# One-key attention in a decoder kernel: token rows turned by plain transposes and read with a stride, result turns one step later

## The chip, the cores and the metric

One Trainium2 chip, one core. The metric is device time of one execution of the whole program in microseconds (us). The program is a decoder of six stages, run one after the other; the change touches the fifth.

## What is computed

The input x has 32 samples of 128 tokens with 256 features, and a context of the same shape. Each stage normalises x, computes, and adds to x. The fifth stage is attention with 16 query heads and one key and value head:

```
qp = (q @ Wq + bq).reshape(B, H, S, hd)          # B=32, H=16, S=128, hd=16; q is the normalised x
kp = k @ Wk + bk                                 # k = v = the context
vp = v @ Wv + bv
att = softmax(einsum('bhsd,btd->bhst', qp, kp) / sqrt(256))
out = einsum('bhst,btd->bhsd', att, vp).transpose(0, 2, 1, 3).reshape(B, S, D)
x = x + out
```

The reshape cuts a sample's 128 x 256 projection into 16 heads of 8 whole rows each, so a head's 128 queries are 8 tokens by 16 blocks of 16 features.

## The kernel before, in words

x stays in SBUF for the whole program as X, partition = token. The tokens aren't in natural order there: partition p = 8c + r holds token 16r + c (`row_order`, L1810), with c from 0 to 15 and r from 0 to 7. This suits the attention's result, which comes back in that order.

`one_key_attention` (L2330) works through 8 groups of 4 samples. Each engine has one instruction stream, written by a loop over 16 steps per group (`each_step`; the step in a group is u, the group i); `due(i, u, at)` places work that is done once a group, `sample(i, u, lag)` work that is done once a sample, on every fourth step. Engines meet only at semaphores, and each works strictly in its order. A group goes through these parts:

- Front, three groups ahead of its softmax. VectorE takes row statistics (L79, steps 9, 10, 11, 14, combined at 15), GpSimd the power and the normalised rows xn (L3034, steps 3 to 6). TensorE turns the rows, so that features lie on partitions, into the PSUM tile pP, half (128 features) by half at steps 9 and 10 (`turn_rows`, L2531). ScalarE copies each half as float16 (xh, L2936, steps 11 and 12), VectorE writes the float16 remainder (xl, L2729, steps 13 and 14). TensorE then projects queries (L2513 and L2518, `project_q`, steps 15 and 0), keys (step 3) and values (step 4).
- `turn_rows` in the kernel before is a full float32 matmul of xn with a permutation matrix, natural, loaded from memory. It turns the rows and brings the tokens into natural order at once.
- Queries take a trip through memory to be cut up (q_Q, m_bounce).
- Measure, 13 units ahead of the softmax: for each unit (4 of the 16 blocks of 16 queries, one sample; 16 units a group) TensorE makes trial scores in pS (L2575), VectorE takes their maximum (L2692). Twice a group the maxima are turned (L2582), negated (L2699, steps 4 and 12) and sent by two small DMAs into Q (L2478, `place_maxima`), where `score` reads them from step 8 and step 0 on.
- Softmax: `score` (L2596) makes one unit in pE, ScalarE takes the exponential (L2962). `score` of unit n waits for the exponential of n - 2; a measure waits for the maximum two places back.
- Result: at steps 1, 5, 9, 13 `weigh` (L2606) multiplies the four units of a sample with values; at 2, 6, 10, 14 ScalarE copies the result (`keep`, L2968); `unturn` (L2615), four TensorE transposes, waits for this copy at steps 3, 7, 11, 15; VectorE divides (`finish`, L2706 and L2710) at 0, 4, 8, 12; GpSimd adds to X (L3048) at 1, 5, 9, 13.

In a step TensorE issues in this order: score, measure, turn of the maxima, weigh, unturn, turn_rows, project_q, project_k, project_v. VectorE: maximum, negate, finish, statistics, xl, the remainder of the queries, the remainder of the keys. While the last two groups are in the softmax, VectorE and ScalarE do the first routing of the next stage as well (`early`, `early_last`).

Of the kernel before, what the change touches and what calls it, by code (L numbers as in the profile page):

```python
# [9 lines left out]
ALU = mybir.AluOpType  # L10
ACT = mybir.ActivationFunctionType
# [3 lines left out]
P = 128  # L15
DC = D // P
GB = 4
GT = GB * S
NG = B // GB
# [4 lines left out]
NH, HD = 16, 16  # L24
HEAD_ROWS = S // NH
# [1784 lines left out]
def row_order():  # L1810

    import numpy as np
    return np.arange(P).reshape(HEAD_ROWS, HD).T.reshape(-1)


def shape_tables():

    import numpy as np
    f = np.float32
    half = HD // 2  # L1820
    base = (np.arange(0, HD, 2, dtype=f) + f(0.4 * HD)) / f(1.4 * HD)
    powers = (np.arange(-(S // 2), S - S // 2, dtype=f) / f(512.0))[:, None]
    scale = base[None, :] ** powers
    inv = (1.0 / 10000.0 ** (np.arange(half, dtype=f) / half)).astype(f)
    ang = np.arange(S, dtype=f)[:, None] * inv[None, :]
    sin, cos = np.sin(ang), np.cos(ang)
    gammas = (1.0 - np.exp(np.linspace(np.log(1.0 / 32.0), np.log(1.0 / 512.0), NH)).astype(f)).astype(np.float64)
    decay = gammas[:, None] ** (np.arange(S) - S // 2)[None, :]
    row = row_order()

    def feature_rows(t, by_head):
        return (t.T[None].astype(np.float64) * by_head[:, None, :] * (16.0 / 256.0)).reshape(P, S).astype(f)

    d = {"cos_q": feature_rows(cos * scale, decay)[:, row], "sin_q": feature_rows(sin * scale, decay)[:, row],
         "cos_k": feature_rows(cos / scale, 1.0 / decay), "sin_k": feature_rows(sin / scale, 1.0 / decay)}
    d["causal"] = (row[None, :] >= np.arange(S)[:, None]).astype(f)
    d["natural"] = (row[:, None] == np.arange(P)[None, :]).astype(f)
    return {n: np.ascontiguousarray(v) for n, v in d.items()}


# [489 lines left out]
def one_key_attention(nc, sems, X, ident, power, A, ahead):  # L2330
# [6 lines left out]
    KEPT = 3  # L2337
    RING = 8
    QUADS, WIDE_V = 4, 32
    WEIGH_AT, TURN_AT, FINISH_AT, ADD_AT = 2, 4, 5, 6  # L2340
    AHEAD_OF_EXP = UNITS - 3
    KEY_ROWS, SHIFT = 3 * HD, 3 * HD
    VCOL = D + P
# [11 lines left out]
    with ExitStack() as scope:  # L2355
        c = Core(nc, scope, sems, "q_")
# [4 lines left out]
        pP = c.ps("pP", [P, 2, 512])  # L2361
# [6 lines left out]
        s = {n: c.sem(n + "_done") for n in names}  # L2368
# [7 lines left out]
        xn = c.sb("xn", [P, GB, D])  # L2376
        xn_done = c.sem("xn_done")
        xh, xl = (c.sb(n, [P, DC, GT], f16) for n in ("xh", "xl"))
# [3 lines left out]
        bias16 = c.sb("bias16", [ONES + 1, width], f16)  # L2382
        rows = c.sb("bias_rows", [P, width], f16)
        ones = c.sb("ones", [P, GT], f16)
        natural = c.sb("natural", [P, P])
        qhl = [c.sb(f"qhl{i}", [P, 2, DC, GT], f16) for i in range(2)]
        Q = [c.sb(f"Q{i}", [P, SLOTS, GB, S], f16) for i in range(KEPT)]
        K = [c.sb(f"K{i}", [P, GT], f16) for i in range(KEPT)]
# [23 lines left out]
        f = {n: c.sem("f_" + n) for n in "stat summed scaled ve".split()}  # L2412
# [10 lines left out]

        def keys(b):
            return slice(b * S, (b + 1) * S)

        def each_step(run):
            for i in range(-4, NG):
                for u in range(UNITS):
                    run(i, u)  # L2430
# [16 lines left out]
        with nc.Block() as block:  # L2447
            @block.sync
            def _(sp):
                def load_context(g):  # L2450
                    if g >= 2:
                        sp.wait_ge(s["v_projected"], g - 1)
                    for t in range(2):
                        sp.dma_start(flat(ctx[g % 2][t][:]), A["ctx_parts"][t, g]).then_inc(ctx_in[g % 2], 16)
# [27 lines left out]
                sp.dma_start(e_behind[:, :], A["behind_expert"].partition_broadcast(P)).then_inc(e["tables_in"], 16)  # L2482
                for at in (0, ONES):
                    sp.dma_start(bias[at:at + 1, :], A["L1_xattn_b"]).then_inc(s["bias_in"], 16)
                sp.dma_start(natural[:, :], A["natural"]).then_inc(s["bias_in"], 16)
                load_context(0)
                sp.wait_ge(split.low_done, split.count)

# [22 lines left out]
            def _(pe):  # L2511
# [10 lines left out]
                def turn_rows(g, dc):  # L2522
                    if dc == 0:
                        pe.wait_ge(xn_done, GB * (g + 1))
                        if g == 0:
                            pe.wait_ge(s["bias_in"], 48)
                        else:
                            pe.wait_ge(s["kl"], g)
                            pe.wait_ge(s["v"], g)
                    for b in range(GB):  # L2530
                        last = pe.matmul(pP[:, dc, keys(b)], xn[:, b, dc * P:(dc + 1) * P], natural[:, :], start=True,  # L2531
                                         stop=True)
                    last.then_inc(s["turned"], 1)

                def project_q(g, a):
# [62 lines left out]
                def weigh(m):  # L2598
                    g, b = divmod(m, GB)
                    pe.wait_ge(s["exp"], QUADS * (m + 1))  # L2600
                    if b == 0:
                        pe.wait_ge(s["v"], g + 1)
                    if m > 0:
                        pe.wait_ge(s["kept"], m)
                    for q in range(QUADS):
                        last = pe.matmul(pR[q * WIDE_V:(q + 1) * WIDE_V, :], vs[g % KEPT][:, b, :],  # L2606
                                         ex[(m * QUADS + q) % RING][:, :], start=True, stop=True)
                    last.then_inc(s["weighed"], 1)

                def unturn(m):  # L2610
                    pe.wait_ge(s["kept"], m + 1)
                    if m > 0:
                        pe.wait_ge(s["out"], m)
                    for j in range(UNIT):
                        last = pe.transpose(pO[:, j, :, :].rearrange("p q e -> p (q e)"),  # L2615
                                            results[m % 2][:, j * S:(j + 1) * S], ident[:, :])
                    last.then_inc(s["unturned"], 1)
# [63 lines left out]

                each_step(step)
                weigh(NG * GB - 1)
                unturn(NG * GB - 1)

            @block.vector
            def _(dve):
# [38 lines left out]

                def low(g, dc):
                    dve.wait_ge(s["xh"], DC * g + dc + 1)
                    dve.tensor_tensor(xl[:, dc, :], pP[:, dc, :], xh[:, dc, :], ALU.subtract).then_inc(s["xl"], 1)  # L2729

                def step(i, u):
                    n = measured(i, u)
# [190 lines left out]
            def _(act):  # L2923
# [8 lines left out]
                def rows_high(g, dc):  # L2932
                    act.wait_ge(s["turned"], DC * g + dc + 1)
                    if g > 0:
                        act.wait_ge(s["q_projected"], DC * g)
                    act.activation(xh[:, dc, :], pP[:, dc, :], ACT.Copy).then_inc(s["xh"], 1)  # L2936

                def q_high(g, a):
                    act.wait_ge(s["q_projected"], DC * g + a + 1)
# [70 lines left out]

                nc.scalar.preload_act_table(ACT.Exp)
                split.high(act)
                act.wait_ge(s["bias_in"], 48)
                act.wait_ge(s["constant"], 1)
                act.activation(rows[0:1, :], bias[0:1, :], ACT.Copy, scale=SCALE).then_inc(s["bias_high"], 1)
                act.activation(bias16[ONES:ONES + 1, :], bias[ONES:ONES + 1, :], ACT.Copy, scale=SCALE)\
# [579 lines left out]
def layout(inputs):  # L3596
# [32 lines left out]
    d["L0_xattn_Wg"], d["L0_xattn_Wo"] = rows(a["L0_xattn_g_w"].T), rows(a["L0_xattn_out_w"].T)  # L3629
    d["L0_xattn_b"] = np.concatenate([a["L0_xattn_g_b"], a["L0_xattn_out_b"]])[None, :]  # L3630
    d.update(shape_tables())

    at = np.zeros((LD, LD), np.int64)
# [55 lines left out]
```

## Time and profile before

| | |
|---|---|
| median of 3 runs | 1567.81 us (1567.77 to 1571.06) |
| the profiled execution's own time | 1569.54 us |
| its span in the trace | 1567.8 us |
| PE busy (TensorE matmul) | 1260.1 us, 80% |
| DVE busy (VectorE) | 1038.4 us, 66% |
| ACT busy (ScalarE) | 769.9 us, 49% |
| POOL busy (GpSimd) | 555.1 us, 35% |

The one-key stage runs from 1084.5 to 1327 us, 15% of the span. The page's chain of work that ended last names only lines of the last stage, since a stage begins behind a barrier of all engines: whatever the one-key stage gains or loses is passed on whole. PE is matmul, PEld the weight load that goes with it; a matmul's shown duration includes its way through the array, so the time from one start to the next is shorter than the duration.

### The profile page before, as it was taken

How to read it: one execution, taken by the hardware profiler on the slowest of the kernel's cores; microseconds unless marked ns; L12 is line 12 of the kernel's file. 1: busy time of each engine (PE TensorE's matmuls, PEld its weight loads, DVE VectorE, ACT ScalarE, POOL GpSimd, SP SyncE). 2: the span in 40 equal slices, each digit the busy share in tenths (PEclk: the TensorE clock that was granted, in tenths of full speed). 3: DMA queues.
4: the chain of work that ended last, by engine and by line, in shares of the span. 5: the costliest groups of instructions: out<-in, count | busy, mean ns of one | idle time of the engine just before them, and what ended most of it. 6: DMA issues, size and time to landing. Idle time of an engine off the chain costs nothing. (4 is left out here: it accounts for less than half of the span.)

```text
span 1567.8 us, 30936 instructions
## 1 busy us (share of the span) xinstructions
PE 1260.1 (80%) x11215; PEld 933.6 (60%) x11215; DVE 1038.4 (66%) x2015; ACT 769.9 (49%) x1433; POOL 555.1 (35%) x507
## 2 busy tenths in 40 slices
PE   4989578889763449999999927893799985999997
PEld 2666356667652339999999916851455542565664
DVE  5998679887755466666666556455677776667554
ACT  4777446656543324444444414033255556666743
POOL 2223158887862014554455311035343311000000
PEclk9999788888866559999999965555799998999998
DMA  7775386446506412322222163000553520242231
GB/s 268 241 241 217 103 142 115 94 93 93 75 2 263 169 54 68 109 90 92 92 92 92 49 234 123 3 1 16 109 133 61 96 35 4 107 136 77 69 126 28
DMA packets 100045, 165.09 MB, mean 105 GB/s; under 512 B 14902, under 2 KB 63802, under 8 KB 98620
## 3 DMA queue, kind: packets, MB, share of 16 engines
q1 hardware_dynamic: 90876, 138.20, 31.5%
q0 software_dynamic: 8640, 24.65, 5.0%
q8 instruction: 96, 1.57, 0.4%
q14 instruction: 49, 0.40, 0.1%
q10 hardware_dynamic: 384, 0.26, 0.1%
HBM read 110.61 MB, written 52.30 MB: 104 GB/s over the span
## 5 line engine op out<-in xcount | busy, mean ns | idle before, releaser
L1781 POOL TENSOR_TENSOR r_siml<-r_sim,r_simh 128x512 f16<-128x512 f32 x128 | 155.6, 1237 | 33.6 <-ACT r_simh L1692 33.4
L1087 POOL DMA_INDIRECT expert_results<-mt_yout,m_deliver x78 | 77.4, 993 | 149.4 <-ACT mt_yout L1175 137.4
L1692 ACT ACTIVATE r_simh<-r_sim 128x512 f16<-128x512 f32 x128 | 79.9, 627 | 87.4 <-DVE r_sim L1555 80.6
L1120 PE MATMUL mt_pU<-mt_xh,m_w 128*128 128x256 f16 x624 | 116.2, 274 | 1.5 <-DVE mt_xl L1205 1.5
L2962 ACT ACTIVATE q_ex<-q_pE 128x512 f32<-128x512 f32 x128 | 75.7, 600 | 83.8 <-PE q_pE L2596 83.8
L1120 PE MATMUL mt_pV<-mt_xh,m_w 128*128 128x256 f16 x624 | 115.7, 274 | 0.0
L2692 DVE TENSOR_REDUCE q_mx<-q_pS 128x4 f32<-128x512 f32 x128 | 86.8, 686 | 41.7 <-PE q_pS L2575 41.1
L1079 POOL DMA_INDIRECT mt_xin<-token_rows,m_fetch x78 | 86.7, 1112 | 68.2 <-POOLq L778 44.7
L1555 DVE TENSOR_TENSOR r_sim<-r_pS,r_causal 128x512 f32<-128x512 f32 x128 | 87.0, 683 | 34.3 <-PE r_pS L1467 34.0
L1169 ACT ACTIVATE mt_hh<-ahead 128x512 f16<-128x512 f32 x78 | 49.2, 631 | 118.3 <-DVE ahead L1214 118.3
L1131 PE MATMUL mt_pY<-m_w,mt_hh 128*128 x624 | 106.4, 273 | 1.0 <-DVE mt_hl L1219 1.0
L3266 PE MATMUL s_pY<-s_w,s_hh 128*128 128x256 f16 x576 | 99.9, 273 | 8.0 <-DVE s_hl L3486 6.6
L1211 DVE TENSOR_TENSOR ahead<-mt_pU,ahead 128x512 f32<-128x512 f32 x78 | 53.9, 692 | 58.4 <-ACT ahead L1163 58.4
L1219 DVE TENSOR_TENSOR mt_hl<-ahead,mt_hh 128x512 f16<-128x512 f32 x78 | 54.0, 692 | 54.3 <-ACT mt_hh L1169 54.3
L3338 ACT ACTIVATE s_h<-s_pU,s_b 128x512 f32<-128x512 f32 x72 | 49.4, 687 | 81.4 <-PE s_pU L3252 81.3
L3479 DVE TENSOR_TENSOR s_hc<-s_h,s_spread_share 128x512 f32<-128x512 f32 x64 | 44.2, 691 | 65.2 <-ACT s_h L3338 65.2
L1120 PE MATMUL mt_pU<-mt_xl,m_w 128*128 128x256 f16 x312 | 85.6, 274 | 0.0
L1120 PE MATMUL mt_pV<-mt_xl,m_w 128*128 128x256 f16 x312 | 85.4, 274 | 0.0
L1131 PE MATMUL mt_pY<-m_w,mt_hl 128*128 x312 | 85.0, 273 | 0.0
L1163 ACT ACTIVATE ahead<-mt_pU 128x512 f32<-128x512 f32 x78 | 46.6, 597 | 66.4 <-PE mt_pU L1120 66.4
L3266 PE MATMUL s_pY<-s_w,s_hl 128*128 128x256 f16 x288 | 78.5, 273 | 0.0
L1483 PE MATMUL r_pO<-r_v,r_simh 128*128 128x16 f16 x1024 | 56.2, 173 | 23.1 <-DVE r_gate L1578 15.3
(587 smaller groups left out, 3751.1 us busy)
## 6 DMA issues: line engine op xcount, KB each, us to landing
s_spread_share<-shares SPq DMA_DIRECT2D x32, 512.0 KB, 6.2
a_pf<-in_L_ffn_W SPq DMA_DIRECT2D x24, 512.0 KB, 6.1
m_w<-split_w SPq DMA_DIRECT2D x6, 2048.0 KB, 22.0
split_w<-a_ph SPq DMA_DIRECT2D x24, 256.0 KB, 3.8
split_w<-a_pl SPq DMA_DIRECT2D x24, 256.0 KB, 4.1
r_kstack<-k_bounce SPq DMA_DIRECT2D x48, 128.0 KB, 4.1
r_qstack<-q_bounce SPq DMA_DIRECT2D x48, 128.0 KB, 5.3
q_Q<-m_bounce SPq DMA_DIRECT2D x24, 256.0 KB, 7.3
```

The source lines that it names most:

```text
L1079: pool.indirect_dma_start(xin[n % INPUTS][:, a, :], None, rows[:, :], bass.IndirectOffsetOnAxis(ap=fetch[:, at:at + 1], axis=0))\
L1087: pool.indirect_dma_start(results[:, :], bass.IndirectOffsetOnAxis(ap=deliver[:, at:at + 1], axis=0), yout[n % 2][:, a, :], None).then_inc ...
L1120: last = pe.matmul(ps[half][:, j, :], W[x][:, e, dc, cols], (xh, xl)[y][p][:, dc, :], start=(m == 0), stop=(m == len(steps) - 1))
L1131: last = pe.matmul(pY[:, a, :], (hh, hl)[x][half][:, j, a * P:(a + 1) * P], W3[y][:, e, half * HALF + j, :], start=half == 0 and j == 0 an ...
L1219: dve.tensor_tensor(hl[half][:, :, :], h[half][:, :, :], hh[half][:, :, :], ALU.subtract)\
L1483: last = pe.matmul(pO[m % 2][:, b % 2 * D + h * HD:b % 2 * D + (h + 1) * HD], (simh, siml)[x][n % RING][:, j * S:(j + 1) * S], vs[y][g % K ...
L1555: dve.tensor_tensor(sim[n % SIMS][:, :].rearrange("p (h t) -> p h t", t=S), pS[n % 2][:, :].rearrange("p (h t) -> p h t", t=S), repeat(tab ...
L1692: act.activation(simh[n % RING][:, :], sim[n % SIMS][:, :], ACT.Copy).then_inc(s["simh"], 1)
L1781: pool.tensor_tensor(siml[n % RING][:, :], sim[n % SIMS][:, :], simh[n % RING][:, :], ALU.subtract)\
L2692: dve.tensor_reduce(mx[:, at:at + UNIT], pS[n % 2][:, :, :], AX, ALU.max).then_inc(s["taken"], 1)
L2962: act.activation(ex[n % RING][:, :], pE[n % 2][:, :], ACT.Exp, scale=ATT).then_inc(s["exp"], 1)
L3266: last = pe.matmul(pY[:, b, :], (hh, hl)[x][k % RING][:, b * S:(b + 1) * S], W2[y][:, j, :], start=(j == 0 and n == 0 and b % 2 == 0), sto ...
```

## The change

The turn of the rows becomes a transpose against the identity that is already in SBUF, so pP holds the tokens in the order of X. ScalarE and VectorE read pP in natural order through a rearranged view: neighbouring elements of the read lie 8 float32 (32 bytes) apart. What they write is contiguous, as before. The matrix natural, its SBUF tile and its load go away. `unturn`, `finish` and the addition to X come one step later, and the last `unturn` but one moves behind the last `weigh`.

```diff
-    WEIGH_AT, TURN_AT, FINISH_AT, ADD_AT = 2, 4, 5, 6
+    WEIGH_AT, TURN_AT, FINISH_AT, ADD_AT = 2, 5, 6, 7
...
-        natural = c.sb("natural", [P, P])
...
+        def natural(dc):
+            return pP[:, dc, :].rearrange("p (b c r) -> p b r c", c=HD, r=HEAD_ROWS)
+
+        def tokens(t):
+            return t.rearrange("p (b r c) -> p b r c", c=HD, r=HEAD_ROWS)
...
-                sp.dma_start(natural[:, :], A["natural"]).then_inc(s["bias_in"], 16)
...
                 def turn_rows(g, dc):
                     if dc == 0:
                         pe.wait_ge(xn_done, GB * (g + 1))
-                        if g == 0:
-                            pe.wait_ge(s["bias_in"], 48)
-                        else:
+                        if g > 0:
                             pe.wait_ge(s["kl"], g)
                             pe.wait_ge(s["v"], g)
                     for b in range(GB):
-                        last = pe.matmul(pP[:, dc, keys(b)], xn[:, b, dc * P:(dc + 1) * P], natural[:, :], start=True,
-                                         stop=True)
+                        last = pe.transpose(pP[:, dc, keys(b)], xn[:, b, dc * P:(dc + 1) * P], ident[:, :])
...
                 each_step(step)
                 weigh(NG * GB - 1)
+                unturn(NG * GB - 2)
                 unturn(NG * GB - 1)
...
-                    dve.tensor_tensor(xl[:, dc, :], pP[:, dc, :], xh[:, dc, :], ALU.subtract).then_inc(s["xl"], 1)
+                    dve.tensor_tensor(tokens(xl[:, dc, :]), natural(dc), tokens(xh[:, dc, :]), ALU.subtract)\
+                       .then_inc(s["xl"], 1)
...
-                    act.activation(xh[:, dc, :], pP[:, dc, :], ACT.Copy).then_inc(s["xh"], 1)
+                    act.activation(tokens(xh[:, dc, :]), natural(dc), ACT.Copy).then_inc(s["xh"], 1)
...
-                act.wait_ge(s["bias_in"], 48)
+                act.wait_ge(s["bias_in"], 32)
```

## Rows read from the trace of the kernel before

**Rows 1.** Busy us by window: span, PE, PEld, DVE, ACT, POOL (instructions), PE clock, DMA, GB/s.

```profile
1198.70:1222.42 23.72, 21.65 (x200) 12.40 (x196) 18.22 (x43) 13.42 (x26) 9.30 (x10) 1.00 0.42 78
1269.67:1293.00 23.33, 17.26 (x152) 9.05 (x148) 20.34 (x52) 12.71 (x24) 5.36 (x6) 1.00 0.19 21
```

**Rows 2.** Waits from 1198.7 to 1222.42 us: who <- whom, total us, times, longest.

```profile
DVE q_mx L2692 <- PE q_pS L2575: 5.2, 7, 1.7
PEld q_pO L2615 <- ACT q_results L2968: 2.1, 3, 0.7
```

**Rows 3.** Timeline, steps 9 to 16: start us, us, engine, line, operation [idle before <-releaser].

```profile
1198.70 1.16 PE L2531 MATMUL q_pP<-q_natural,q_xn 128*128 128x128 f32 x8
...
1199.69 0.38 PE L2596 MATMUL q_pE<-q_Q,q_K 128*128 128x512 f16 x1
...
1200.13 1.11 PE L2531 MATMUL q_pP<-q_natural,q_xn 128*128 128x128 f32 x8
1200.33 0.69 DVE L2692 TENSOR_REDUCE q_mx<-q_pS 128x4 f32<-128x512 f32 x1 [0.72 <-PE q_pS L2575]
...
1201.52 0.61 PE L2615 MATMUL q_pO<-ident,q_results 128*128 128x128 f32 x4
...
1201.96 0.38 PE L2596 MATMUL q_pE<-q_Q,q_K 128*128 128x512 f16 x1
...
1202.33 0.42 DVE L79 BATCH_NORM_STATS2 q_rs_stat<-X 128x6 f32<-128x256 f32 x1
...
1202.66 0.68 DVE L2692 TENSOR_REDUCE q_mx<-q_pS 128x4 f32<-128x512 f32 x1
...
1203.45 0.23 DVE L2706 RECIPROCAL q_rec<-q_pO 128x16 f32<-128x16 f32 x1
...
1204.06 0.68 DVE L2692 TENSOR_REDUCE q_mx<-q_pS 128x4 f32<-128x512 f32 x1
...
1206.28 0.66 PE L2615 MATMUL q_pO<-ident,q_results 128*128 128x128 f32 x4 [0.51 <-ACT q_results L2968]
1206.31 0.68 DVE L2729 TENSOR_TENSOR q_xl<-q_pP,q_xh 128x512 f16<-128x512 f32 x1
...
1207.04 0.39 PE L2513 MATMUL q_pP<-q_ones,q_bias_rows 128*128 128x512 f16 x1
...
1208.56 0.38 PE L2596 MATMUL q_pE<-q_Q,q_K 128*128 128x512 f16 x1
```

**Rows 4.** Single VectorE lines, whole trace: count, then ns min/median/max.

```profile
L3464 DVE TENSOR_TENSOR sr_left<-first_share,sr_parts x4: 264/269/272, 1333.3 to 1494.3; 128x64 f32<-128x64 f32 x4
...
L3466 DVE TENSOR_TENSOR sr_left<-sr_left,sr_parts x4: 224/226/226, 1333.8 to 1494.9; 128x64 f32<-128x64 f32 x4
```

**Rows 5.** Timeline, second half of the period, columns as in group 3.

```profile
1217.15 1.14 SPq L2478 DMA_DIRECT2D q_Q<-q_mrow  x2
...
1219.09 1.29 DVE L2692 TENSOR_REDUCE q_mx<-q_pS 128x4 f32<-128x512 f32 x2
```

**Rows 6.** The tile q_mrow, whole trace: from issue to landing of its DMAs.

```profile
DMA to landing us min/median/max: 1.7/1.8/3.0
```

**Rows 7.** Start of the stage by windows, columns as in group 1.

```profile
1097.00:1099.00 2.00, 1.78 (x9) 1.49 (x7) 1.02 (x2) 0.78 (x2) 0.00 (x0) 0.53 0.00 0
...
1100.20:1103.20 3.00, 3.00 (x14) 1.28 (x14) 1.29 (x8) 0.60 (x1) 2.10 (x2) 1.00 0.00 0
...
1116.00:1119.30 3.30, 3.30 (x9) 1.21 (x8) 0.69 (x1) 0.60 (x1) 3.17 (x3) 0.50 0.00 0
```

**Rows 8.** Timeline of the start of the stage, TensorE, columns as in group 3.

```profile
1100.20 0.39 PE L2513 MATMUL q_pP<-q_ones,q_bias_rows 128*128 128x512 f16 x1 [1.42 <-DVE q_xl L2729]
...
1113.61 0.61 PE L2513 MATMUL q_pP<-q_ones,q_bias_rows 128*128 128x512 f16 x1 [2.17 <-DVE q_xl L2729]
...
1127.91 1.92 PE L2531 MATMUL q_pP<-q_natural,q_xn 128*128 128x128 f32 x8
```

**Rows 9.** Timeline, end of the stage, columns as in group 3.

```profile
1322.44 0.66 PE L2615 MATMUL q_pO<-ident,q_results 128*128 128x128 f32 x4 [0.96 <-ACT q_results L2968]
```

More of the change, by code:

```diff
@@ L1836, in shape_tables @@
     d["causal"] = (row[None, :] >= np.arange(S)[:, None]).astype(f)
-    d["natural"] = (row[:, None] == np.arange(P)[None, :]).astype(f)
     return {n: np.ascontiguousarray(v) for n, v in d.items()}
```

## The prediction

> **What bounds the kernel now.** I read the one-key stage alone; everything behind it begins at a barrier, so its gain is the kernel's. The windows come first. From its second group on the stage repeats every 23.72 us, with TensorE busy 21.65 of them and VectorE 18.22 [rows 1]. The reader is to see that TensorE leads, that VectorE isn't far behind, and that in the last groups, where VectorE also does routing for the next stage, the order turns: 20.34 of 23.33 us against 17.26. Then the waits of one period: three times 0.7 us for ScalarE's copy of a result ahead of `unturn` (2.1 in all); VectorE in turn waits 5.2 us for trial scores [rows 2]. Last the timeline, for the spacing of starts [rows 3]: score and measure take 0.44 (1199.69 to 1200.13), a maximum starts 0.64 after its score (1200.33), four turns by natural take 0.99 (1198.70 to 1199.69; eight records, two passes each), four transposes of `unturn` 0.44 (1201.52 to 1201.96; four records). On VectorE a statistic takes 0.33 (1202.33 to 1202.66), maximum and negation 0.79, `finish` 0.61 (1203.45 to 1204.06), a maximum 0.60 (two in 1.29, less one's tail of 0.69) [rows 5]. I take 0.60 for xl too.
>
> **Part 1: transposes for the permuting matmul.** Shape, type and number equal those of `unturn`, so 0.44 stands for 0.99: 0.55 less for each of the two turns of a group, 8.8 us of TensorE time over 16. How much of that moves the end is the question. At step 15 `project_q` waits for the second xl: this ends at 1206.99 and `project_q` starts at 1207.04 [rows 3]. In front of it stands VectorE's queue, and that has two openings only: 0.72 us ahead of the maximum at 1200.33 and 0.36 ahead of the next, both because the turns delay the trial scores. So I walk one period anew, 0 being the first turn (1198.70). Scores start at 0.44, 1.32 and 1.76. VectorE: maxima 1.08 to 1.68, 2.02 to 2.62 and 2.96 to 3.56 with statistics between them. The measure of step 13 waits for the last until 3.70, so its maximum is 4.12 to 4.72, `finish` to 5.34, first xl to 5.94, maximum to 6.54, statistic to 6.88, second xl with its tail to 7.56. `project_q` starts at 7.61 where it started at 8.34: 0.73 gained of 1.10. TensorE then stands still for 1.8 us ahead of it.
>
> **Part 2: results turned one step later.** The copy (step 2 of 4) is long done when `unturn` now comes, behind another score and measure. All four of a group move; so do `finish` and the addition on GpSimd. On TensorE `unturn` now stands behind the turn of the maxima at steps 4 and 12, where it fills a wait for a maximum. In the first half of the period the 0.7 is worth nothing more, since `project_q` waits for VectorE anyway; worse, the 0.44 of that `unturn` used to fill this wait and now comes behind the first half of `project_q`: +0.44. In the second half two waits go: -1.38. What is late next there: the keys' projection waits about 0.18 for the queries' remainder, and the measure of step 8 about 0.56 for the maximum of step 6, since `finish` moves from step 4 to 5, right ahead of the keys' remainder and two maxima (today these run without a gap from 1219.09 [rows 5]). On GpSimd the addition of step 5 comes at 6, between the third and the fourth normalised row; the rows stay about 1.5 us ahead of the turn. Sum for a period: -0.73 + 0.44 - 1.38 + 0.18 + 0.56 = -0.93 us.
>
> On SP's queue nothing moves, but the maxima's two DMAs get less time. Two issues take 1.14 us, so the second starts about 0.57 after the first [rows 5], and lands 1.8 later [rows 6]. In the walk the score of step 8 follows the first issue by 2.6 us, and 0.57 + 1.8 = 2.37 fits; at the longest landing, 3.0, it would cost 0.9 a group, partly in the place of the 0.56.
>
> **Part 3: strided reads, which the trace has nowhere in this form.** Per group two on ScalarE (hidden: the copies end over 2 us before VectorE takes them) and two on VectorE (on the walk's path). Nearest rows: the same subtraction of 64 elements takes 269 ns with one operand in rearranged order, 226 without [rows 4]. That is 0.67 ns per element, 0.34 us for 512: the upper bound. The lower is nothing, for no reason shows why a read by stride should gain. That row reads SBUF in runs of eight; `finish` reads PSUM in runs of 16 with gaps and shows no excess I can name. I take nothing and keep 0.68 a group, 4 us in all, for the range.
> A rule of the Trainium skill speaks against the change here. "Advanced Engine Details and Errata", section Memory Cachelines, says that PSUM is served in lines of two float32 and that every two consecutive elements should be contiguous; the new read has no such pair. By rows 4 that would turn the sum into about -5.
>
> **Part 4: the load of natural.** 64 KB once at the start; ScalarE's bias rows waited for it beside GpSimd's normalisation, which is the later. Nothing, either way within 0.3.
>
> **Start of the stage.** TensorE is at half clock there while it turns (0.53 [rows 7]). In the third group a turn's eight records last 1.92 in all, 1.76 without the last one's tail [rows 8], and VectorE waits on two of them; 0.88 each can go. I take -1.5. In the first group two such turns are alone on the path: -1.7 if TensorE is at full clock for the first projections as before (1.00 in 1100.20 to 1103.20), but these are 14 matmuls of 0.22 (seven in 1207.04 to 1208.56 [rows 3]); at half clock they take 3.1 more. Either is possible, since half the work that preceded the rise is gone: I take 0, from -1.7 to +1.4.
>
> **End of the stage.** Two waits of 0.7 after 1269.67 go before VectorE binds: -1.4. In the last group scores stand behind `unturn` and its wait (0.96 at 1322.44 [rows 9]); four such waits sum to 3.2 us, and the exponentials, which then bind, give back about 2.3. Against that, the last but one `unturn` now stands behind the last `weigh`; its `finish` ends about 0.7 later than the last copy, so the last `unturn` starts 0.7 later. Together -3.0.
>
> **Sum.** Five periods -4.7, start -1.5, end -3.0: -9.2 us. The profiled execution took 1569.54 us, 1.7 more than its span and than the median; it would take 1560.3, the median 1567.81 becomes 1558.6. About 0.2% (3.1 us) is what can be told from no change.
>
> **The rivals.**
> A, strided reads cost VectorE 0.34 each: the walk's `project_q` starts at 8.29, periods gain only about 0.3; with start and end 1561 to 1563. For it: rows 4. Against: other memory, other run length.
> B, hidden: VectorE, or the maxima's DMAs, take back the periods whole, and the clock takes the start; only the end's gain is left, less some: 1566. For it: VectorE at 18.22, and a walk in which new waits already take back over half of the 2.5 us freed. Against: its idle 5.2 us.
> C, slower: the clock. Once before, after TensorE stood still for 2.17 us up to 1113.61, the next projections ran at half clock until 1119.3 (0.50 in 1116.00 to 1119.30), 5.7 us [rows 7, 8]. The walk makes a standstill of 1.8 us ahead of every `project_q`. If each were followed by such a stretch, that is half of 5.7, 2.9 us, a group: five times 2.9 less 9.2 gives +5, 1573. It decides from 1.9 us a group. Against: after the pause of 1.42 us ahead of 1100.20 the clock was full [rows 7, 8]; the steady part shows 1.00 throughout, and TensorE is busy some 19 of 22.8 us.
> The skill's page "TensorE: Matmul & The Clock Gate", Part 4, adds that transposes don't count as activity for the clock; by that rule natural's matmuls also held the clock up where transposes won't, and C would be the likelier. The turns of the results, transposes in the middle of this stage, run at clock 1.00 here [rows 1], but among matmuls, so no row settles it.
> D, that the change doesn't do what it says: no; both edits are plain.
>
> **How the numbers follow.** Forecast 1558.6: 0.58. A: 0.20. B: 0.14. C: 0.08. The forecast's own range is 1555 to 1562 (start +-1.6, end +-1, DMAs +0.9 a group at worst). The range for 8 in 10 reaches through A and to B's edge: 1554 to 1565. A is faster by over 0.2%; of B two thirds lie within. Faster 0.82, same 0.10, slower 0.08.
>
> **What would show it.** Right: L2531 as 64 single records at 0.11 us spacing; a period of about 22.8 us; the wait for ScalarE's results gone from TensorE's list before the last group; new waits of 1.8 us ahead of L2513 for the xl line and some half us ahead of a measure; L2729 still 0.68. Wrong: L2729 at 1.0 (A); a period above 23.4 (B); clock under 1.00 between 1140 and 1300 (C). If ScalarE's L2936 passed 1.6 us it too would come on the path.

## The result and the profile after

The changed kernel took 1563.59 us (median of 8; before 1568.66 in the same comparison), ratio 0.997 with a 95% interval of 0.9957 to 0.9983. A second comparison gave 1564.1 against 1567.7, ratio 0.9982 (0.9968 to 0.9996). So it is faster, by 3.6 to 5.1 us at the medians, where 9.2 was forecast; the time lies in the stated range of 1554 to 1565. Its first profiled execution was its longest (1566.88 us, span 1565.2), the second 1565.07 (span 1563.3).

Below, a time "from the stage's start" counts from ScalarE's first instruction of the stage, "the last part" runs from the first matmul of the eighth turn of rows to the end of GpSimd's last addition, and the stage ends with it. A profile shows one execution: the stage took 241.2 us before and 240.3 and 237.6 in the two profiles of the changed kernel, and what lies outside the stage took 1326.6, 1324.8 and 1325.8 us (1323.9 to 1330.2 over all profiles here), though no edit touches it.

Two periods by windows, columns as in [rows 1], and behind the "..." two stretches of the end:

```profile
1170.90:1194.31 23.41, 20.42 (x192) 11.35 (x188) 18.22 (x43) 13.43 (x26) 9.32 (x10) 1.00 0.46 80
1194.31:1217.42 23.11, 20.46 (x191) 11.35 (x187) 18.12 (x42) 13.43 (x26) 9.31 (x10) 1.00 0.44 81
...
1288.35:1300.63 12.28, 11.25 (x112) 6.80 (x109) 7.44 (x16) 5.90 (x11) 1.30 (x2) 0.72 0.01 2
...
1310.25:1315.26 5.01, 4.75 (x17) 1.36 (x16) 3.70 (x17) 2.00 (x5) 0.72 (x1) 0.50 0.04 10
```

TensorE's work fell by 1.2 us a period (21.65 to 20.46; 1.10 were forecast), the period by 0.3 to 0.6. VectorE is as busy as before. The clock is 1.00 in the steady part; in the end it stands between its two levels (0.50 is 1.2 GHz, 1.00 is 2.4).

The waits of the second of these periods, as in [rows 2]:

```profile
DVE q_mx L2693 <- PE q_pS L2575: 4.7, 7, 1.7
...
PE q_pP L2516 <- DVE q_xl L2730: 1.5, 1, 1.5
...
PE q_pE L2596 <- DMA q_Q<-q_mrow: 0.6, 1, 0.6
...
PEld q_pS L2575 <- DVE q_mx L2693: 0.5, 2, 0.4
```

The waits for ScalarE's results are gone; two that were forecast stand in their place (for xl, for a maximum), and one that was said to fit: the score of step 8 waits for the maxima's DMA.

The timeline of the same period, columns as in [rows 3]:

```profile
1194.31 0.66 PE L2532 MATMUL q_pP<-ident,q_xn 128*128 128x128 f32 x4
1194.80 0.38 PE L2596 MATMUL q_pE<-q_Q,q_K 128*128 128x512 f16 x1
...
1201.96 0.39 PE L2516 MATMUL q_pP<-q_ones,q_bias_rows 128*128 128x512 f16 x1 [1.55 <-DVE q_xl L2730]
...
1209.68 0.39 SPq L2465 DMA_DIRECT2D m_bounce<-q_qhl  x1
...
1211.62 1.14 SPq L2482 DMA_DIRECT2D q_Q<-q_mrow  x2
...
1213.75 0.68 DVE L2725 SCALAR_TENSOR_TENSOR q_K<-q_pP,q_K 16x512 f16<-16x512 f32 x1
1214.47 1.89 DVE L2693 TENSOR_REDUCE q_mx<-q_pS 128x4 f32<-128x512 f32 x3
1214.95 0.39 PE L2596 MATMUL q_pE<-q_Q,q_K 128*128 128x512 f16 x1 [0.60 <-DMA q_Q<-q_mrow]
1215.22 0.40 PE L2575 MATMUL q_pS<-q_KM,q_Q 128*128 128x128 f16 x4
...
1217.42 0.66 PE L2532 MATMUL q_pP<-ident,q_xn 128*128 128x128 f32 x4
```

A turn takes 0.49 (1194.31 to 1194.80) where it took 0.99. The queries' projection starts 7.65 us after the first turn (1201.96 less 1194.31), where the walk had 7.61; the standstill ahead of it is 1.55, not 1.8. The second half of the walk doesn't hold as well: the measure of step 8 starts at 1215.22, when the first of the three maxima is done.

The tile of the remainders and that of the maxima:

```profile
L2730 DVE TENSOR_TENSOR q_xl<-q_pP,q_xh x16: 673/680/692, 1095.0 to 1247.2; 128x512 f16<-128x512 f32 x16
```

```profile
DMA to landing us min/median/max: 1.7/2.4/3.5
```

The first read 673/680/693 before, so the read by stride costs VectorE nothing. The second read 1.7/1.8/3.0 [rows 6], over both pairs of a group's maxima. Only the pair sent at step 4 has a waiting score, that of step 8. Its second transfer took 1.8 us to land in the four steady periods of the kernel before, and 3.1, 2.7 and 3.0 in those of the changed kernel that take 23.41, 23.11 and 23.38; the longest landings, 3.0 before and 3.5 after, are of the other pair.

### The profile page after: what moved, and what is told of

Same layout as the page of the kernel before. It is cut to its first block and busy times, and to the rows that moved or that the text cites. A ratio compares the mean times of both kernels' runs of the same rounds, so it can differ in the third digit from the quotient of the medians.

```text
span 1565.2 us, 30806 instructions
## 1 busy us (share of the span) xinstructions
PE 1254.8 (80%) x11151; PEld 926.1 (59%) x11151; DVE 1038.0 (66%) x2015; ACT 769.5 (49%) x1433; POOL 555.2 (35%) x507
```

## Each part alone

```diff
turn_only:     WEIGH_AT, TURN_AT, FINISH_AT, ADD_AT = 2, 4, 5, 6     (rest as changed)
late_only:     WEIGH_AT, TURN_AT, FINISH_AT, ADD_AT = 2, 5, 6, 7     (rest as before)
late_strided:  - pe.transpose(pP[:, dc, keys(b)], xn[...], ident[:, :])
               + pe.matmul(pP[:, dc, keys(b)], xn[...], ident[:, :], start=True, stop=True)
```

> The transposes and the strided reads alone; the results are turned back at their old step. Theory (the two parts act in different halves of a group): in the trace of the changed kernel the projection of the queries starts 0.69 us earlier after a group's first turn (7.65 against 8.34), and this needs the transposes alone. So the period goes from 23.72 to about 23.0, five times 0.7 is 3.5, and start and end add 0 to 2 more: 3.5 to 5.5 us below the kernel before, ratio 0.9965 to 0.998. Rival (the parts need each other, because the wait for ScalarE's copies takes the place of the turns): under 1.5 us below, ratio above 0.999, period above 23.5.

> The results turned back one step later alone, with the permuting matmul and plain reads as before. Theory: the two waits of 0.69 us for ScalarE's copy go, but by the trace of the changed kernel a group gives back 0.44 (a turn of results behind the first half of the queries' projection), 0.24 (the keys' projection waits for the queries' remainder) and 0.79 (the measure of step 8 waits for a maximum), and the maxima's DMA some 0.15 on the mean. That is +0.24 a group, five times 1.2, against 1 to 2.5 won at the end: from 1.5 us below to 1 us above the kernel before, ratio 0.999 to 1.0005. Rival (the prediction's terms: -0.2 a period and -3.0 at the end): 4 us below, ratio 0.9975.

> The changed kernel with its transposes replaced by two-pass matmuls against the identity, so that TensorE works as long on a turn as before, and only the reads by stride and the later step are left. Compared with the later step alone it prices the strided reads in time, not only in the rows. Theory: 680 ns for the remainder either way, so the two agree within 1 us. Rival A of the prediction (0.34 us for each of two remainders a group, in front of the queries' projection): some 4.8 us above the later step alone over seven groups.

Measured: turn_only 1562.8 us, ratio 0.9979 (0.997 to 0.9989). late_only 1569.43, ratio 1.0034 (1.0019 to 1.005). late_strided 1569.37, ratio 1.0021 (1.0009 to 1.0033), its periods the same as late_only's (24.08 to 24.09). The windows of one period, of turn_only and of late_only:

```profile
1192.20:1215.15 22.95, 20.78 (x192) 11.44 (x188) 18.23 (x43) 13.40 (x26) 9.31 (x10) 1.00 0.44 83
```

```profile
1195.41:1219.49 24.08, 21.58 (x199) 12.31 (x195) 18.22 (x42) 13.42 (x26) 9.31 (x10) 1.00 0.45 81
```

The first expectation held. The transposes alone take 0.77 off a period, as much as the first half of the walk gave (0.73), and alone they are as fast as the whole change, within the intervals. The second missed to the bad side: the later step costs 0.37 us a period, and 2.5 us in all by the medians, 5 by the ratio. The third held: strided reads cost nothing in time either, and rival A is out.

From the timelines, the starts on TensorE in us after a group's first turn in a steady period, and from the profiles the last part:

| kernel | queries' projection | its 2nd half | keys' projection | values' | period | last part |
|---|---|---|---|---|---|---|
| before | 8.34 | 10.30 | 15.40 | 17.46 | 23.72 | 80.9 |
| turn_only | 7.57 | 9.53 | 14.63 | 16.69 | 22.95 | 79.8 |
| late_only | 8.62 | 11.02 | 15.23 | 17.73 | 24.08 | 83.1 |
| changed | 7.65 | 10.05 | 14.26 | 16.76 | 23.11 to 23.41 | 83.5, 81.1 |
| back_one (below) | 7.65 | 9.61 | 13.54 | 16.04 | 22.40 | 78.8 |
| soon_back (below) | 7.38 | 9.34 | 13.27 | 15.76 | 21.60 | 78.2 |

The last full period of back_one is 22.65 and that of soon_back 22.37.

The row of late_only shows where a wait that was removed came back: 0.28 ahead of the projection (`finish` now stands right before the remainder in VectorE's queue), 0.44 within it (a turn of results between its halves), 0.24 ahead of the keys' projection (5.10 less the removed turn and wait of 1.13 would be 3.97; it is 4.21), and the rest, 0.79, ahead of the measure of step 8: -1.38 + 0.28 + 0.44 + 0.24 + 0.79 = +0.37.

## Which waits hold the period

store_behind asks for the maxima's DMA, the other three for VectorE's queue and the place of one turn. Four numbers in brackets are for the four turns of results of a group, in order:

```diff
store_behind:  - g = due(i, u, -29)    (store_q)
               + g = due(i, u, -28)
back_one:      TURN_AT, FINISH_AT, ADD_AT = (5,5,4,5), (6,6,5,6), (7,7,6,7)
spread:        TURN_AT, FINISH_AT, ADD_AT = (5,5,5,5), (6,8,5,5), (7,9,6,6)
soon_back:     TURN_AT, FINISH_AT, ADD_AT = (5,5,4,5), (5,5,5,5), (6,6,6,6)
```

> The changed kernel, with the store of the queries issued on SP one step later, behind the second half's maxima instead of 2 us ahead of them. Theory: the maxima's DMAs then land in 1.7 to 2.4 us instead of 3.5, the wait ahead of the score of step 8 falls from 0.8 to 1.1 us to under 0.3, but the measure behind it waits for VectorE's maximum as before, so a period can't get shorter than 23.1. It gains only what the long periods (23.4) have above the short ones (23.1): 0.15 on the mean, five times 0.8, about 1562.8 where the changed kernel takes 1563.6. Rival (the DMA's wait is what ate the forecast gain): periods of 22.4 to 22.8, 3 to 5 us below the changed kernel, 1559 to 1560.5.

> The changed kernel with one result in four turned back at its old step: the one that now stands behind the first half of the queries' projection (step 0) goes back ahead of it (step 15), where TensorE waits 1.55 us for the remainder anyway. Theory (the term +0.44 of the prediction): the period falls by 0.44, from 23.25 to 22.8, six times that with the end: 2.2 to 2.6 us below the changed kernel. Rival (VectorE or the maxima's DMA bind a little later and take it back): under 0.5 us, periods above 23.1.

> The changed kernel with the four divisions of a group moved to where VectorE waits: to step 15 instead of 13 (behind the second remainder of the rows), to step 0 instead of 1 (ahead of the first remainder of the queries), to step 4 instead of 5 (ahead of the keys' remainder); the results are turned at the steps of the change. Theory (VectorE's queue sets both waits that the trace shows, 1.55 us ahead of the projection and the one ahead of the measure of step 8): the projection starts 0.6 earlier, the keys' projection 0.24, the measure up to 0.27 where the maxima's DMA then binds: periods of 22.1 to 22.4, 4 to 5.5 us below the changed kernel. Rival (the DMA of the maxima sets the period): still 23.0 to 23.4, under 1 us.

> The changed kernel with every division in the step of its turn instead of one later, and the one turn of results of step 0 back at step 15. Theory: 0.44 as in the kernel with that one turn back, 0.27 since the division of step 12 fills an idle stretch of VectorE ahead of the remainders, 0.24 for the keys' projection, and up to 0.27 ahead of the measure of step 8: periods of 22.1 to 22.4, 4 to 5.5 us below the changed kernel. Rival (the division now waits for its turn inside VectorE's queue and holds back the maxima behind it): periods of 22.8 and more, within 2 us.

store_behind took 1581.33 us, ratio 1.0091 (1.0073 to 1.0108), with periods of 24.2 to 29.5. Its timeline holds both answers. TensorE around step 8 of one group:

```profile
1172.23 0.17 PE L2516 MATMUL q_pP<-q_bias_rows,q_ones 128*128 128x16 f16 x1
...
1175.63 0.38 PE L2596 MATMUL q_pE<-q_Q,q_K 128*128 128x512 f16 x1
...
1176.38 0.40 PE L2575 MATMUL q_pS<-q_KM,q_Q 128*128 128x128 f16 x4 [0.38 <-DVE q_mx L2693]
...
1178.59 0.65 PE L2532 MATMUL q_pP<-ident,q_xn 128*128 128x128 f32 x4
```

The score starts without a gap on TensorE, yet the measure follows the values' projection by 4.15 us (1176.38 less 1172.23), exactly as in the short periods of the changed kernel (20.91 less 16.76). So VectorE's maximum sets 23.11, and the DMA only the excess of the longer ones: the theory held there. What it left out is the rest of SP's queue (SP is SyncE, which issues the DMAs):

```profile
1199.55 1.63 SPq L2458 DMA_DIRECT2D q_ctx<-ctx_parts  x2
1201.29 0.37 SPq L2465 DMA_DIRECT2D m_bounce<-q_qhl  x1
1205.41 1.30 SPq L2475 DMA_DIRECT2D q_Q<-m_bounce  x3
1208.05 15.68 SPq L2482 DMA_DIRECT2D q_Q<-q_mrow  x4
```

The store now stands behind the context's loads, SP waits for its landing before it can issue the load, and the first half's maxima are issued 2.6 us behind 768 KB of loads instead of 6.7. Its longest landing of maxima was 7.4 us, its longest wait 4.00. An issue moved by one step made 18 us.

back_one: 1559.91 us, ratio 0.996 (0.9948 to 0.9973), 4.2 below the changed kernel, periods 22.40. The table shows the term of 0.44 between the halves, and 0.28 more ahead of the keys' projection, because `finish` no longer stands before the queries' remainder. A wait of over 0.3 us for the maxima's DMA appears in one period only. Little more than half of this was expected.

spread: 1563.25, ratio 0.9972 (0.996 to 0.9984). Periods of 22.05 to 22.85: VectorE's order is worth 0.7 us a period, less than expected, and the DMA's wait of 0.7 to 1.1 stays in three of them. Its last part took 82.9 us, about as long as in the other kernels that turn every result one step later to the end (below), and gave the gain back.

soon_back: 1558.72, ratio 0.9956 (0.9941 to 0.9971). Three periods of 21.60, the lowest, better than expected, and 5.4 us below the changed kernel. TensorE stands still for 1.1 us of it, against 3.0 in the changed kernel's period of 23.41, with the same work:

```profile
1190.37:1211.97 21.60, 20.49 (x191) 11.27 (x188) 18.12 (x43) 13.32 (x26) 9.30 (x11) 1.00 0.48 88
```

What is left in this period is one wait for a result, 0.5 us ahead of the turn at step 15, and one of 0.4 for a maximum; the DMA's wait is gone here and stands again, with 0.90 us, in the period of 22.37.

## The clock at the start

```diff
turn_twice:    + for _ in range(2):
                     last = pe.transpose(pP[:, dc, keys(b)], xn[...], ident[:, :])
after_filled, before_filled (in TensorE's waits of the first three groups):
  + pe.matmul(pE[0][:, :], ones[:, 0:P], ones[:, :], start=True, stop=True)
    3 after each of the first 3 normalised rows of groups 0 and 1;
    2, 2 (6 in group 1) and 2 after the copies and the first remainder
```

> The changed kernel with every transpose of the rows issued twice (the second writes the same result), so that TensorE works on a turn as long as the permuting matmul did, but with transposes. In six profiles so far the clock behind the stage's first turns was 0.50 in 12.0 to 14.4 us from the stage's start and 0.66 to 0.78 in 14.4 to 17.6 with transposes, and 0.78 to 0.88 and 1.00 with two-pass matmuls. Theory (the kind of instruction decides, as the page on the clock gate of the Trainium skill has it): 0.50 and at most 0.80 again, although the work is doubled; the start is then the slowest of all, and the whole time that of the later step alone plus about 1.5 us, 1571. Rival (the duration of the busy stretch decides): 0.78 or more and 1.00, the whole as the later step alone, 1569.4.

> The changed kernel with idle matmuls (128x512, into a bank for scores that isn't in use yet) in TensorE's waits of the first three groups: between the arrivals of the normalised rows, and ahead of the queries' projection behind each copy and each remainder. Nothing else moves. Theory (in the start the clock sets the time of the projections: the first at 0.50 for 3.4 us, the second for 5.5, the third for 2.9): at full clock these three take half, so the first score comes 3 to 6 us earlier after the stage's start than the 50.4 us of the changed kernel, and the whole time falls by as much, to 1558 to 1561. Rival (the normalised rows of GpSimd and VectorE set the start): the first score within 1 us of 50.4.

> The kernel before, with nothing but the idle matmuls of the start. Theory (the clock in the start has nothing to do with the change: both kernels lose to it, and a projection at full clock is worth the same): 3 to 6 us below the kernel before, ratio 0.996 to 0.998, first score 3 to 5 us earlier. Rival (they only pay where the turns are transposes, since these let the clock fall): under 1 us below it.

The windows from 12.0 to 14.4 and 14.4 to 17.6 us from the stage's start (the last three columns are clock, DMA share, GB/s), of the kernel before:

```profile
1097.81:1100.21 2.40, 0.98 (x6) 0.69 (x6) 1.72 (x6) 0.60 (x1) 0.00 (x0) 0.78 0.00 0
1100.21:1103.41 3.20, 3.20 (x15) 1.33 (x16) 1.32 (x8) 0.60 (x1) 2.31 (x3) 1.00 0.00 0
```

of the changed kernel:

```profile
1096.03:1098.43 2.40, 1.76 (x5) 0.66 (x6) 1.28 (x8) 0.00 (x0) 0.97 (x1) 0.50 0.00 0
1098.43:1101.63 3.20, 3.20 (x12) 1.22 (x11) 0.69 (x1) 0.60 (x1) 3.10 (x4) 0.66 0.00 0
```

and of turn_twice:

```profile
1097.66:1100.06 2.40, 0.99 (x6) 0.57 (x5) 1.72 (x6) 0.60 (x1) 0.00 (x0) 0.78 0.00 0
1100.06:1103.26 3.20, 3.20 (x15) 1.30 (x14) 1.21 (x6) 0.69 (x2) 2.43 (x3) 1.00 0.00 0
```

TensorE's line ahead of these windows of turn_twice:

```profile
1094.85 3.68 PE L2533 MATMUL q_pP<-ident,q_xn 128*128 128x128 f32 x16 [23.51 <-POOL q_xn L3037]
```

The theory fell. After a standstill of 23.51 us TensorE did nothing but these 16 transposes, and the clock rose behind them just as behind the 16 passes of the matmuls. With turns of the old length, of either kind, the first projection runs at full clock; with turns of half the length it begins at half clock. Doubling changes the number of passes and the time together, so these runs don't say which of the two counts. By the rule of the Trainium skill that the prediction cited ("TensorE: Matmul & The Clock Gate", Part 4: transposes don't count as activity for the clock), turn_twice should have shown 0.50; it shows 0.78 and 1.00. Its time, 1571.99, ratio 1.0014 (0.9994 to 1.0033), is that of the later step alone within the spread.

The idle matmuls show what the clock costs. The first score came 44.90 us from the stage's start in after_filled, against 50.6 and 50.4 in the changed kernel (50.2 to 50.8 in all nine profiles with its turns and no idle matmuls); in before_filled 47.93 against 52.22. From 28.5 to 31.0 us, behind the second group's turn, the changed kernel and after_filled show:

```profile
1112.53:1115.03 2.50, 2.50 (x7) 0.91 (x6) 0.03 (x1) 0.00 (x0) 2.28 (x3) 0.50 0.38 37
```

```profile
1114.10:1116.60 2.50, 2.48 (x21) 1.20 (x19) 1.59 (x3) 0.68 (x2) 2.50 (x3) 1.00 0.00 0
```

after_filled: 1561.41 us, ratio 0.9957 (0.9939 to 0.9974), 2.7 below the changed kernel's median in another comparison, where the intervals overlap; before_filled: 1563.82, ratio 0.9974 (0.9961 to 0.9988), 3.8 below the kernel before, in the same comparison. Both kernels lose to half clock in the start, whatever turns the rows, and the rival, that only transposes do, is out.

But the 52.22 of the kernel before is one of two outcomes. late_only has the same instructions up to its first score, and no idle matmul; there this came at 47.80, and in late_strided at 48.09. Behind the second group's turn, from 28.5 to 31.0 us, the kernel before and late_only show:

```profile
1114.31:1116.81 2.50, 2.50 (x7) 0.91 (x6) 0.01 (x1) 0.00 (x0) 2.30 (x3) 0.50 0.34 33
```

```profile
1113.54:1116.04 2.50, 2.50 (x12) 0.94 (x10) 0.71 (x2) 0.60 (x1) 2.29 (x3) 1.00 0.33 34
```

So with the same instructions the first score moves by 4.4 us from one execution to another, where the profiles differ in the granted clock; that is as much as the profile of before_filled seemed to win, and what the idle matmuls are worth there is read from the medians, 3.8 us. The trace of the kernel before, from which the prediction was made, holds the late outcome.

## The end of the stage

```diff
tail_filled (last group, except steps 7 to 10):
  + for _ in range(2):
  +     pe.matmul(pP[:, 1, GT // 2:GT], Wq[0][:, 0, 0:P], xh[:, 0, 0:GT // 2], start=True, stop=True)
last_back:  TURN_AT, FINISH_AT, ADD_AT = (5,)*26 + (4,)*6, (6,)*26 + (5,)*6, (7,)*26 + (6,)*6
```

after_again is the changed kernel itself.

> The changed kernel itself once more, beside three variants of it, as their yardstick, and for a second profile of its last groups. Its first profile was of its longest execution (1566.9 against 1563.6); in it the last two groups show TensorE at 0.50 to 0.77 of its clock in several stretches, and from the start of the eighth turn of rows to the end of the stage it took 83.5 us against 80.9 before. Theory (the clock in the last groups differs from one execution to the next): steady periods again 23.11 and 23.41, the last part shorter than 83.5 by 1 to 3 us. Rival (half clock there is fixed by the order of the work): the same stretches, 83.5 again.

> The changed kernel with two idle matmuls (128x256, into a part of PSUM that nothing reads any more) in each step of the last group save four. They cost 0.2 us a step, where TensorE waits for ScalarE. Theory (the clock): the half-clock stretches of the last 45 us (0.72 to 0.76, 0.61 to 0.75, 0.50 to 0.61) go to 1.00, and the stage's last part falls from 81 to 83.5 us to 79 to 80.5: 1 to 2.5 us below the changed kernel. Rival (ScalarE and VectorE set the last group, the clock of TensorE is beside the path): within 0.5 us, or slower by what the matmuls take.

> The changed kernel with the last six turns of results, their divisions and additions at their old steps, so that the last group is ordered as before. By the traces so far the stage's last part takes 80.9 us before, 79.8 with the transposes alone, 83.1 with the later step alone, 81.1 and 83.5 with both. Theory (in the last group the later step wins nothing, since ScalarE and the routing on VectorE set the pace there, and it loses 0.8 us at the very end and lets TensorE's half-clock matmuls on the path): the last part falls to 78 to 80 us, the whole by 1.5 to 3 us below the changed kernel, 1560.5 to 1562.5. Rival (the loss comes from the groups before, by VectorE's routing behind the turned rows): under 0.5 us.

after_again showed the last part at 81.1 us, 2.5 shorter than the first profile with the same instructions, its periods 23.11, 23.16, 23.12 and 23.37. The half-clock stretches lay elsewhere: 1.00 in the first steps behind the period where the first profile had 0.77 (6.23 us against 7.34), and 1.00 against 0.72 in a later one (3.50 against 4.78). So up to 2.5 us of the end differ from one execution to the next.

tail_filled: 1564.53, ratio 0.9974 (0.9958 to 0.9991), no gain. Its matmuls raised the clock of one stretch, from the 117th of the 128 scores to the 121st, from 0.66 (after_again) to 0.94, and it took 9.60 us against 9.63: TensorE's clock doesn't pace the group there, as the rival said. ScalarE is busy for 9.20 of these 9.60 us, which points to it. The same stretch of tail_filled and of best_last (below), which has the old order in its last group:

```profile
1298.58:1308.18 9.60, 4.09 (x27) 1.67 (x25) 6.31 (x26) 9.20 (x13) 0.73 (x1) 0.94 0.01 3
```

```profile
1288.46:1297.51 9.05, 5.39 (x21) 1.64 (x19) 5.25 (x21) 8.27 (x12) 0.72 (x1) 0.61 0.01 1
```

last_back: 1563.03, ratio 0.9979 (0.9964 to 0.9994). Its last part took 79.5 us, as expected, but the whole is only about a us below the changed kernel, which these runs can't tell from nothing. The last turns of results, in after_again and in last_back:

```profile
1318.80 0.66 PE L2615 MATMUL q_pO<-ident,q_results 128*128 128x128 f32 x4
1320.36 0.63 PE L2615 MATMUL q_pO<-ident,q_results 128*128 128x128 f32 x4 [0.90 <-DVE q_out L2711]
```

```profile
1314.14 0.66 PE L2623 MATMUL q_pO<-ident,q_results 128*128 128x128 f32 x4 [0.96 <-ACT q_results L2978]
1316.51 0.66 PE L2623 MATMUL q_pO<-ident,q_results 128*128 128x128 f32 x4 [0.72 <-ACT q_results L2978]
```

From the end of the last exponential to the end of the stage the order of before takes 4.14 us and the later step 4.79, in every kernel of either kind: 0.65, where the prediction set 0.7 for the last turn. The waits of 0.96 that it hoped to remove are back in last_back, and the kernel isn't slower for it: they weren't on the path.

All the profiles together separate order from clock in the end. From the 105th of the 128 exponentials to the end of the stage the nine profiles with every result one step later take 41.9 to 44.9 us, the five with the old order in the last group 38.1 to 39.9. Part of this is the order itself, whatever the clock: the stretch of the two lines above takes 9.60 to 9.63 us in all twelve profiles with the later turns in the last group, at clocks of 0.60 to 0.95, and 8.57 to 9.05 in the five others, at 0.61 to 0.97; the last turn adds its 0.65. Another part is the clock: from the 109th score to the 113th tail_filled takes 5.98 us at 1.00, as before (6.03), and seven of the eight others with the later step 6.57 to 7.51 at 0.73 to 0.88.

## A version faster than both

```diff
best:       soon_back + the idle matmuls of the start
best_last:  best, with the last six turns of results at TURN_AT 4
```

> Both that helped so far in one kernel: the divisions in the step of their turn with one turn of results back at step 15, and the idle matmuls of the start. Theory (start and period add): the 21.6 us period and a first score before 47.5 us; 3 to 6 us below the 1558.7 of the kernel without the idle matmuls, 1553 to 1556. Rival (the two overlap, since the start's gain runs into the first periods): less than 2 us below it.

> The fastest kernel so far (divisions in the step of their turn, one turn of results back, idle matmuls in the start) with the turns of the last six results at their old step as well. Theory: its last part falls from 79.4 to under 78.5, 0.7 to 2 us below it, 1549 to 1550.4. Rival (the last group is paced by ScalarE's exponentials and table loads alone): no difference, 1551.

best: 1551.06 us against 1568.3, ratio 0.9879 (0.9856 to 0.9902), 7.7 below soon_back's median, where 3 to 6 were expected. In the profiles its stage is 3.4 us shorter than soon_back's (224.2 against 227.6), so 3.4 is what the traces explain. best_last: 1552.14, ratio 0.99 (0.9878 to 0.9921), no gain on top.

## Why the prediction was right or wrong

**What bounds the kernel; the sign.** Right: TensorE led, VectorE bound ahead of the projection, and the change is faster, by 0.30% and 0.18% in the two comparisons. The size is about half, by medians 3.6 to 5.1 of 9.2 us.

**The sum by parts.** From the stage's start to the fourth turn, over the next four periods, and in the last part (the fifth period and the end) the forecast was -1.5, -3.7 and -3.9 us. The two profiles of the changed kernel show -1.7, -1.9, +2.6 and -1.7, -2.1, +0.2.

**Part 1, transposes.** Right. 0.50 less for a turn, of which 0.69 of about 1.0 a group reached the projection (0.73 forecast), and alone they take 0.77 off the period.

**Part 2, the later step.** This step failed, and with it the end that rests on it (below). Forecast with the rest at -0.93 a period; the changed kernel shows -0.61 in its short periods and -0.31 in its long ones, -0.5 on the mean. By term: behind the first half of the projection +0.44, measured 0.44. The keys' projection waiting for the remainder +0.18, measured 0.24. The measure of step 8 +0.56: this was mis-sized; the waits ahead of it cost 0.78 (-0.61 less -0.69, +0.44, -1.38 and +0.24), since `finish` stands right ahead of the keys' remainder and both ahead of the maximum. The prediction has no walk for the step alone; late_only shows that against the old turns it is a loss of 0.37.

**The maxima's DMA, "2.37 fits".** Failed in some periods. The 1.8 held with the queries' store 3.1 us ahead, as in the steady periods of before, turn_only and before_filled; the later step brings the store to 1.9 us ahead (1209.68 and 1211.62), and there the second transfer that step 8 waits for lands in 1.8 in some steady periods and in 2.5 to 3.1 in others. It cost 0.05 to 0.30 a period beyond the maximum's wait.

**Part 3, strided reads.** Right: 680 ns before and after. The rule of the Trainium skill's page "Advanced Engine Details and Errata", Memory Cachelines, is not borne out here: no pair of the read is contiguous, and VectorE shows no excess.

**Part 4.** Right: the first turn comes 9.19 us from the stage's start in both kernels.

**Start, -1.5.** The size came out by luck. The fourth group's turn began at 63.76 us from the stage's start, before 65.45 (-1.7), but late_only reached it at 62.20 with the old turns, and last_back and tail_filled, whose start is the changed kernel's, at 62.31 and 62.78: against that outcome of the old start the new one gains nothing. The -1.5 was read from a turn at half clock in the third group, and which turns run at half clock differs between executions. Of the two cases for the first group the one at half clock came, and it took back what its turn won.

**End, -3.0.** Failed, and the largest miss: with a period's -0.9 the last part was to be 3.9 us shorter, and it took 0.2 us more in one execution and 2.6 in the other. The last turn's 0.7 was right (0.65). The 2.3 for the last group were wrong: removing TensorE's waits for the copies there removed nothing, and the order of the later step costs 0.6 to 1.1 us in one stretch of four scores alone. The clock of an execution adds to it, up to 1.5 us in another. Which wait holds the four scores longer is open; ScalarE is the busiest engine there.

**Rivals.** A: out by rows and by late_strided. B said that VectorE or the maxima's DMAs take back the periods whole, 1566; they took back half, and the truth lies between the forecast and B. The measured 1563.6 is near A's 1561 to 1563, but not for A's reason. C: its standstill of 1.55 us stood ahead of every projection in the steady part, and the clock stayed 1.00 behind it; its half-clock stretches came at the start and in the end only. Its one row for this was misread: the clock stood at 0.50 already during the turn ahead of that pause (1109.20 to 1111.40), so the pause of 2.17 us hadn't brought it down. "Busy some 19 of 22.8" was a slip as well: 21.65 less 1.10 is 20.55, and 20.4 to 20.5 were measured.

## What to carry to other kernels

When an instruction is moved by a step, list what it now stands in front of in each queue: here the division moved with its turn, into the one place of VectorE's queue where two transfers and two waits of TensorE depended on what came behind it. Walk each part alone as well as both together, as a sum can hide that one of them loses. And where a fill phase runs at half clock while its engine waits for rows, try idle matmuls in those waits: in the start of this stage they were worth more than the shorter turns. Before a start is priced from one trace, look at the same stretch in a second execution.

## What was not expected of the hardware

Doubled transposes raise the clock of TensorE as two-pass matmuls do (0.78 and 1.00 in the same windows, against 0.50 and 0.66 with single transposes). ScalarE's copy took 597 ns at the median before and 619 in the changed kernel, hidden; the strided read isn't the reason, since turn_only, late_strided and turn_twice have it as well and show 597. A transfer of 4 KB, landed in 1.8 us at the median before, took up to 7.4 behind 768 KB of loads. And one kernel's executions on one chip lie up to 8 us apart (after_again: 1561.12 to 1568.89), more than most of the differences told here. Set against the times of the changed kernel itself, back_one, soon_back, best and best_last are clearly below it; after_filled and last_back aren't.
